# Layer-norm roots by a power on GpSimd in place of Newton steps, a joint root at the end of layer 2, and scaling of a pair placed behind other work

### What is the reference?

```python
def _layernorm(x, axis=-1, eps=1e-05):
    m = jnp.mean(x, axis=axis, keepdims=True)
    v = jnp.var(x, axis=axis, keepdims=True)
    return (x - m) / jnp.sqrt(v + eps)

x = x + jnp.tanh(g_xattn[0]) * L0_attention(_layernorm(x), ctx)    # 16 heads, 64 keys
x = x + jnp.tanh(g_ffn[0])   * L0_experts(_layernorm(x))           # top 1 of 8
x = x + jnp.tanh(g_xattn[1]) * L1_attention(_layernorm(x), ctx)    # one head
x = x + jnp.tanh(g_ffn[1])   * L1_adapter(_layernorm(x))
x = x + jnp.tanh(g_xattn[2]) * L2_attention(_layernorm(x), ctx)    # 16 heads
x = x + jnp.tanh(g_ffn[2])   * L2_low_rank(_layernorm(x))
x = x + jnp.tanh(g_xattn[3]) * L3_attention(_layernorm(x), ctx)
x = x + jnp.tanh(g_ffn[3])   * L3_experts(_layernorm(x))           # top 2 of 8

def _ln(x, g, b):
    return (x - mean(x)) * rsqrt(var(x) + 1e-05) * g + b

def L3_attention(xx, ee):
    x = _ln(xx, ln1_g, ln1_b)        # directly on the output of _layernorm
    x = x + mha_1(x, x)              # norms lnx, lny, ln3 inside; MLP with gelu
    x = _ln(x, ln2_g, ln2_b)
    return x + mha_2(x, ee)
```

### What was edited?

`root` on GpSimd is now one addition of EPS and one `tensor_tensor` with `ALU.pow` and an exponent tile of -0.5. All stages named above use it; `newton_root` is gone. At the end of layer 2 (`twice=True`) the root is that of the norm and of the norm on its result together, (v (1 + EPS) + EPS^2)^-0.5, and the first of the two norms in `l3p` leaves the kernel. In `l1a`, `l1f` and `l3p` a pair is scaled one step later in VectorE's list, behind another pair's work. The adds on GpSimd are interleaved with the roots.

```diff
--- before.py
+++ after.py
@@ -116,25 +116,6 @@
     return ap.rearrange("(c p) -> p c", p=P)
 
 
-def newton_root(eng, drain, var, v, t, y):
-
-    eng.tensor_scalar(v, var, EPS, None, ALU.add)
-    drain()
-    eng.tensor_scalar(y.bitcast(I32), v.bitcast(I32), -0.5, NEWTON_SEED, ALU.mult, ALU.add)
-    drain()
-    for step in range(3):
-        eng.tensor_tensor(t, y, y, ALU.mult)
-        drain()
-        eng.tensor_tensor(t, t, v, ALU.mult)
-        drain()
-        eng.tensor_scalar(t, t, -0.5, 1.5, ALU.mult, ALU.add)
-        drain()
-        last = eng.tensor_tensor(y, t, y, ALU.mult)
-        if step < 2:
-            drain()
-    return last
-
-
 def vector_root(nc, dve, var, h, t, y):
 
     nc.vector.tensor_scalar(t, var, EPS, None, ALU.add)
@@ -151,7 +132,7 @@
         dve.drain()
 
 
-def layer_norm(core, ctx, sem, name, on_vector=False, two_pairs=False):
+def layer_norm(core, ctx, sem, name, on_vector=False, two_pairs=False, twice=False):
 
 
 
@@ -197,7 +178,15 @@
         pool.wait_ge(measured, j + 1)
         if j >= 2:
             pool.wait_ge(normalised, j - 1)
-        newton_root(nc.gpsimd, pool.drain, mv[:, j % 2, :, 1], v[:, 0:2], t[:, 0:2], rs[:, j % 2, :]).then_inc(rooted, 1)
+        p = 2 * (j % 2)
+        if j == 0:
+            nc.gpsimd.memset(t[:, :], -0.5)
+        if twice:
+            nc.gpsimd.tensor_scalar(v[:, p:p + 2], mv[:, j % 2, :, 1], 1.0 + EPS, EPS * EPS, ALU.mult, ALU.add)
+        else:
+            nc.gpsimd.tensor_scalar(v[:, p:p + 2], mv[:, j % 2, :, 1], EPS, None, ALU.add)
+        pool.drain()
+        nc.gpsimd.tensor_tensor(rs[:, j % 2, :], v[:, p:p + 2], t[:, 0:2], ALU.pow).then_inc(rooted, 1)
 
     def normalise(dve, j, src, dst):
 
@@ -1944,7 +1933,7 @@
         probs_ready, probs_turned, probs_stored = sem("probs_ready"), sem("probs_turned"), sem("probs_stored")
         out_ready, out_added = sem("out_ready"), sem("out_added")
         (norm_measure, norm_root, norm_normalise, norm_turn, norm_store,
-         norm_stored) = layer_norm(core, ctx, sem, "l1a_norm", on_vector=True, two_pairs=True)
+         norm_stored) = layer_norm(core, ctx, sem, "l1a_norm")
         bq_wide = sb("bq_wide", [P, DC, P])
         keys_t, values = sb("keys_t", [P, DC, BK]), sb("values", [P, D])
         fold_q, score_bias = sb("fold_q", [P, DC, BK]), sb("score_bias", [P, BK])
@@ -1964,6 +1953,8 @@
             @block.gpsimd
             def _(pool):
                 nc.gpsimd.memset(ex[:, :, :, :, :], 0.0).then_inc(zeroed, 1)
+                for j in range(PAIRS):
+                    norm_root(pool, j)
 
             @block.tensor
             def _(pe):
@@ -2057,6 +2048,8 @@
                 dve.wait_ge(fold_stored, 2)
                 dve.wait_ge(zeroed, 1)
                 for j in range(PAIRS + 4):
+                    if 3 <= j <= PAIRS + 2:
+                        norm_normalise(dve, j - 3, tiles_of(core["x"]), tiles_of(core["xn"]))
                     if 1 <= j <= PAIRS:
                         k = j - 1
                         dve.wait_ge(exped, k + 1)
@@ -2087,7 +2080,6 @@
                                                        ALU.add).then_inc(out_added, 1)
                         dve.drain()
                         norm_measure(dve, k, tiles_of(core["x"]))
-                        norm_normalise(dve, k, tiles_of(core["x"]), tiles_of(core["xn"]))
         clear_semaphores()
 
 
@@ -2130,7 +2122,7 @@
         const_made, bias_added = sem("const_made"), sem("bias_added")
         hid_ready, hid_stored, out_ready, out_added = sem("hid_ready"), sem("hid_stored"), sem("out_ready"), sem("out_added")
         (norm_measure, norm_root, norm_normalise, norm_turn, norm_store,
-         norm_stored) = layer_norm(core, ctx, sem, "l1f_norm", on_vector=True, two_pairs=True)
+         norm_stored) = layer_norm(core, ctx, sem, "l1f_norm")
         base_t = sb("base_t", [P, DC, D])
         inv = sb("inv", [E, 3, D])
         inv_t = sb("inv_t", [P, 3, DC, E])
@@ -2214,12 +2206,19 @@
                         gather(conv[:, b, c, :], conv_rows, where[:, c, b:b + 1], E * D)
                         gather(down[:, b, c, 0:R], down_rows, where[:, c, b:b + 1], E * D)
                     gather(up[:, b, :], up_rows, where[0:R, 2, b:b + 1], E * R)
-                pool.wait_ge(const_made, 1)
-                for j in range(PAIRS):
+                def add_bias(j):
                     for u in range(2):
                         i = 2 * j + u
                         last = nc.gpsimd.tensor_tensor(core["x"][:, i, :], core["x"][:, i, :], const[:, j // (PAIRS // B), :], ALU.add)
                     last.then_inc(bias_added, 1)
+
+                pool.wait_ge(const_made, 1)
+                for j in range(3):
+                    add_bias(j)
+                for j in range(PAIRS):
+                    norm_root(pool, j)
+                    if j + 3 < PAIRS:
+                        add_bias(j + 3)
 
             @block.tensor
             def _(pe):
@@ -2425,7 +2425,7 @@
         p_ready, p_stored, hid_ready, hid_stored = sem("p_ready"), sem("p_stored"), sem("hid_ready"), sem("hid_stored")
         q_ready, q_stored, out_ready, out_added = sem("q_ready"), sem("q_stored"), sem("out_ready"), sem("out_added")
         (norm_measure, norm_root, norm_normalise, norm_turn, norm_store,
-         norm_stored) = layer_norm(core, ctx, sem, "l2f_norm", on_vector=True)
+         norm_stored) = layer_norm(core, ctx, sem, "l2f_norm", twice=True)
         pr = sb("pr", [P, 2, PAIR])
         ht = sb("ht", [P, 2, FC, PAIR])
         qr = sb("qr", [P, 2, PAIR])
@@ -2623,10 +2625,8 @@
         mid_made, low_made = sem("mid_made"), sem("low_made")
         v_ready, v_stored = sem("v_ready"), sem("v_stored")
         sent = [sem("sent0"), sem("sent1")]
-        (norm1_measure, norm1_root, norm1_normalise, norm1_turn, norm1_store,
-         norm1_stored) = layer_norm(core, ctx, sem, "l3p_norm1", on_vector=True)
         (norm2_measure, norm2_root, norm2_normalise, norm2_turn, norm2_store,
-         norm2_stored) = layer_norm(core, ctx, sem, "l3p_norm2", on_vector=True)
+         norm2_stored) = layer_norm(core, ctx, sem, "l3p_norm2")
         yt = sb("yt", [P, DC, T])
 
         places = [entry[1][1][kind][n][:, 2 * h:2 * h + 2, :].rearrange("p r n -> p (r n)").rearrange("p (m n) -> p m n", n=512)
@@ -2670,7 +2670,11 @@
 
             @block.gpsimd
             def _(pool):
+                norm2_root(pool, 0)
+                norm2_root(pool, 1)
                 for k in range(PAIRS):
+                    if k + 2 < PAIRS:
+                        norm2_root(pool, k + 2)
                     for m in range(2 * BANKS):
                         pool.wait_ge(mid_made, 2 * BANKS * k + m + 1)
                         nc.gpsimd.tensor_tensor(parts[k % 2][2][:, m, :], rest[:, m, :], parts[k % 2][1][:, m, :],
@@ -2746,19 +2750,30 @@
                                                    parts[k % 2][0][:, m, :], ALU.mult, ALU.subtract).then_inc(rest_made, 1)
 
                 dve.wait_ge(weights_in, weights_total)
-                def both_norms(j):
-                    norm1_measure(dve, j, tiles_of(core["xn"]))
-                    norm1_normalise(dve, j, tiles_of(core["xn"]), tiles_of(x1))
-                    affine_rows(nc, dve, x1[:, 2 * j:2 * j + 2, :], ln1)
+
+                def affine_and_measure(j):
+                    pair = x1[:, 2 * j:2 * j + 2, :]
+                    nc.vector.tensor_tensor(pair, core["xn"][:, 2 * j:2 * j + 2, :],
+                                            ln1[:, 0, :].unsqueeze(1).to_broadcast([P, 2, D]), ALU.mult)
+                    dve.drain()
+                    nc.vector.tensor_tensor(pair, pair, ln1[:, 1, :].unsqueeze(1).to_broadcast([P, 2, D]), ALU.add)
+                    dve.drain()
                     norm2_measure(dve, j, tiles_of(x1))
+
+                def scale_rows(j):
                     norm2_normalise(dve, j, tiles_of(x1), tiles_of(core["xn"]))
 
-                both_norms(0)
-                both_norms(1)
+                affine_and_measure(0)
+                affine_and_measure(1)
+                scale_rows(0)
+                scale_rows(1)
                 for k in range(PAIRS):
                     if k + 2 < PAIRS:
-                        both_norms(k + 2)
-                    for m in range(2 * BANKS):
+                        affine_and_measure(k + 2)
+                    remainder(k, 0)
+                    if k + 2 < PAIRS:
+                        scale_rows(k + 2)
+                    for m in range(1, 2 * BANKS):
                         remainder(k, m)
         clear_semaphores()
 
@@ -3061,12 +3076,12 @@
             bias_added, front_ready, front_added = sem("bias_added"), sem("front_ready"), sem("front_added")
             heads_in = [sem(f"heads_in{j}") for j in range(PAIRS)]
             (norm0_measure, norm0_root, norm0_normalise, norm0_turn, norm0_store,
-             norm0_stored) = layer_norm(core, ctx, sem, name + "_norm0", on_vector=True)
```

(41 more changed lines are left out.)

### What did one profiled run look like?

One profiled execution on the slowest core, in us unless ns is written; L12 is line 12 of the kernel. 1 busy time (PEld: TensorE's weight loads), 2 busy tenths in 40 slices (PEclk: granted clock), 3 DMA queues, 4 the chain that ended last, 5 costly groups with the idle time before them and its releaser, 6 DMA issues. The chain is left out here.

```text
span 2410.8 us, 35435 instructions
## 1 busy us (share of the span) xinstructions
PE 2003.7 (83%) x12041; PEld 1505.4 (62%) x12105; DVE 1345.0 (56%) x3335; ACT 938.4 (39%) x1866; POOL 497.4 (21%) x1078
## 2 busy tenths in 40 slices
PE   5992893456877486999999989969979789999998
PEld 4671782444444264666666657855558578888897
DVE  4871005624872774888888865867726563223332
ACT  4220221122334244888888862323333242222232
POOL 0223003030112022222222222110250021222222
PEclk9996995658997798999999999989989899999999
DMA  2004441000002049333333313020000144555585
GB/s 91 1 1 147 141 135 47 1 27 15 1 1 31 1 119 243 87 89 88 89 89 89 89 36 95 1 56 11 1 14 1 35 151 157 173 174 164 162 280 176
DMA packets 163857, 199.28 MB, mean 83 GB/s; under 512 B 41446, under 2 KB 132004, under 8 KB 157537
## 3 DMA queue, kind: packets, MB, share of 16 engines
q1 hardware_dynamic: 152912, 181.64, 25.7%
q0 software_dynamic: 10048, 15.34, 2.8%
q10 hardware_dynamic: 720, 0.07, 0.0%
HBM read 162.38 MB, written 36.77 MB: 83 GB/s over the span
## 5 line engine op out<-in xcount | busy, mean ns | idle before, releaser
L2994 DVE TENSOR_REDUCE l3s_mx<-banks 128x1 f32<-128x1024 f32 x256 | 308.4, 1215 | 30.3 <-PE banks L2893 29.6
L1608 PE MATMUL banks<-l3f_xrt,l3f_w 128*128 128x256 f32 (+1 forms) x1536 | 275.5, 340 | 1.5 <-issue 1.5
L1608 PEld LDWEIGHTS banks<-l3f_xrt,l3f_w 128*128 128x128 f32 x1536 | 248.3, 191 | 26.7 <-issue 1.7
L2893 PE MATMUL banks<-l_stack 128*128 128x512 bf16 x960 | 250.1, 383 | 15.3 <-PEq L44 12.5
L1893 DVE TENSOR_SCALAR l3f_sg<-banks 128x256 f32<-128x256 f32 (+1 forms) x192 | 71.9, 375 | 280.4 <-PE banks L1608 280.4
L222 PE MATMUL banks<-ident,xn_tokens 128*128 128x128 f32 x320 | 64.2, 336 | 172.2 <-DVE xn_tokens L211 146.9
L222 PEld LDWEIGHTS banks<-ident,xn_tokens 128*128 128x128 f32 x320 | 45.6, 170 | 195.8 <-DVE xn_tokens L211 125.4
L2985 ACT ACTIVATE x_features<-banks,l3s_mx 128x1024 f32<-128x1024 f32 x128 | 142.4, 1113 | 25.5 <-DVE l3s_mx L2994 24.1
L2893 PEld LDWEIGHTS banks<-l_stack 128*128 128x128 bf16 x1024 | 100.6, 98 | 80.8 <-issue 16.4
L1675 ACT ACTIVATE l3f_sg<-l3f_sg 128x256 f32<-128x256 f32 (+1 forms) x192 | 72.3, 377 | 201.8 <-DVE l3f_sg L1893 201.8
L2985 ACT ACTIVATE xn_tokens<-banks,l3s_mx 128x1024 f32<-128x1024 f32 x128 | 142.4, 1113 | 19.2 <-DVE l3s_mx L2994 19.1
(11 more groups left out here) (570 smaller groups left out, 3799.8 us busy)
## 6 DMA issues: line engine op xcount, KB each, us to landing
l3f_w<-in_L_ffn_gate_up_w_dram SPq DMA_DIRECT2D x24, 2048.0 KB, 8.3
l3f_w<-in_L_ffn_down_w_dram SPq DMA_DIRECT2D x24, 1024.0 KB, 7.3
l0f_w<-in_L_ffn_W_dram SPq DMA_DIRECT2D x16, 1024.0 KB, 5.6
l_stack<-l_q_part SPq DMA_DIRECT2D x64, 256.0 KB, 6.1
l_stack<-l_k_part SPq DMA_DIRECT2D x64, 256.0 KB, 11.7
l_q_part<-l_stack SPq DMA_DIRECT2D x24, 256.0 KB, 3.1
l_k_part<-l_stack SPq DMA_DIRECT2D x24, 256.0 KB, 3.7
l_values<-l3p_vs SPq DMA_DIRECT2D x16, 256.0 KB, 3.7
```

What stands on the lines that cost most here:

```text
L1608: last = nc.tensor.matmul(ps[:, f % 4, h * PAIR:h * PAIR + size(t)], w1_sb[:, p, dc, h * FF + f * P:h * FF + (f + 1) * P], xrt[:, p, dc, 0 ...
L2893: last = nc.tensor.matmul(ps[:, 2 * (v % SCORES) + h, :], stack[p][0][s][:, r, si * P:(si + 1) * P], stack[p][1][s][:, r, h * 512:(h + 1) ...
L2994: nc.vector.tensor_reduce(mx[:, v % RING:v % RING + 1], ps[:, 2 * (v % SCORES):2 * (v % SCORES) + 2, :].rearrange("p a n -> p (a n)"), AX_ ...
```

### What were the times without the change?

| what | before |
|---|---|
| time, median of 3 | 2416.69 us |
| profiled execution, its own time | 2412.36 us |
| its span | 2410.8 us, 35435 instructions |
| TensorE (PE) busy | 2003.7 us, 83% |
| VectorE (DVE) busy | 1345.0 us, 56% |
| ScalarE (ACT) busy | 938.4 us, 39% |
| GpSimd (POOL) busy | 497.4 us, 21% |
| mean granted TensorE clock | 0.915 of full speed |
| DMA in the slice from 904 to 964 us | 243 GB/s, busy share 0.9 |

### What did the forecast say?

No single engine was taken to bound the touched parts; VectorE bounds layer 3's projection, TensorE the MLP stages except their tails. Gains 25 + 9 + 8 + 11 + 3 + 13 = 69 us, less 9, gave 2357 us, range 2332 to 2382.

### Did it help?

Change in run time: -3.9%.

The changed kernel takes 2321.51 us, the median of 4 runs (2320.41 to 2322.54), against 2415.53 us of the kernel before on the same chip (2411.15 to 2417.02): a ratio of 0.9614, 95% interval 0.9597 to 0.963, or 94 us less. The forecast was 2357 us with a range of 2332 to 2382, so the direction was right and the gain was half as large again as forecast.

The account below looks back on a forecast made before the run.

Parts of the forecast that it names:

- The wide attentions: Three wide attentions: the power shortens nine 3.9 us waits by some 3 us each, about half on the path: 13 us.
- The 9 us taken off for stores and handovers: Whole kernel: 9 us deducted from the 69 us sum of gains for stores to memory and new handovers.
- the estimate of TensorE's time a pair: Projection of layer 3: TensorE needs as much as 11.3 us a pair with values and transposes.
- 28 were forecast ahead of the deduction: Low-rank stage and projection of layer 3 together: 28 us, with 3 from the low-rank stage and 25 from the projection.
- 3 + 7 were forecast: Low-rank stage gives 3 us; the two pairs that open the projection of layer 3 give 7 us.
- 18 were: Projection of layer 3: 2.6 us for each of seven pairs, 18 us.
- The estimated round of 1.2 us: A round over GpSimd takes 1.2 us, estimated from small GpSimd operations of 0.2 us with handovers.
- The adapter: Adapter of layer 1: same form as the one-head attention, where TensorE stands still and VectorE loses roots: 8 us.
- The attention with one head: One-head attention: TensorE stands still 6.27 us every second pair; VectorE loses 10.7 us in four double pairs: 9 us counted.
- the tails of the MLP stages: Ends of both MLP stages: roots on VectorE keep TensorE waiting 9.89 us; each tail gives 5 to 6 us, 11 together.
- the projection's passing from VectorE to TensorE: Projection of layer 3: VectorE, the bound before, loses about 7.3 us a pair and falls below TensorE.
- The strongest way to a slower kernel: A GpSimd power costs 7 us; 20 of 72 roots on the path cost 86 us, giving 2478 us; chance of slower 0.03.

### Why was the prediction right about the side and wrong about the size?

**The main cause of the measured 94 us: the root became short.** A round over GpSimd, from the variance to VectorE's scaling, takes 1.20 us with the power, in which the power itself is 0.71 us. Before it was 4.78 us by Newton steps on GpSimd and 2.68 us on VectorE. The changed kernel with Newton steps put back on GpSimd, and its places and order kept, took 2519 us: 198 us over the changed kernel and 105 us over the one before. So moving the roots to GpSimd and reordering lose without the short root. Two parts of the 94 us were isolated: the power alone in the three wide attentions (those with 16 heads) gave 28.8 us, and the joint root for two norms in a row, which saves a measuring, a root and a scaling a pair, 17.6 us.

The rest, some 47 us, is read from stage times in the two traces, whose spans differ by 89.8 us: 15.7 us in the adapter, 14.3 in the two MLP stages, and 16.5 in the low-rank stage and the projection (32.9 us less the 16.4 that the joint root is worth there), against 1.8 us lost in the attention with one head. In these stages the roots stood in VectorE's list before. How much of their gain comes from the power and how much from leaving that list is open: neither the power on VectorE, nor Newton steps kept on VectorE in the new order, was tried.

**The wide attentions: forecast 13 us, measured 28.8.** This step failed worst. The prediction took 3 us off each of nine waits and then put only half of that on the path. With the power put into these three stages alone, VectorE's waiting fell by 28.1 us and the time by 28.8: all of it was on the path. Eight of the nine waits stood at the last two or three pairs of a stage, where TensorE had little other work left and ended up waiting for the scaling. The end of one of these stages, two rows before and two after:

```profile
741.30 0.74 DVE L211 TENSOR_SCALAR xn_tokens<-x_tokens,l2a_norm_mv,l2a_norm_rs 128x256 f32<-128x256 f32 x2 [4.78 <-POOL l2a_norm_rs L132]
742.14 1.09 PE L222 MATMUL banks<-ident,xn_tokens 128*128 128x128 f32 x4 [6.45 <-DVE xn_tokens L211]
```

```profile
709.98 0.74 DVE L200 TENSOR_SCALAR xn_tokens<-x_tokens,l2a_norm_mv,l2a_norm_rs 128x256 f32<-128x256 f32 x2 [1.20 <-POOL l2a_norm_rs L189]
710.81 0.63 PE L211 MATMUL banks<-ident,xn_tokens 128*128 128x128 f32 x4 [3.29 <-DVE xn_tokens L200]
```

No row supported the factor of a half.

**The 9 us taken off for stores and handovers: too much.** The transfers to memory do hold the projection at its end: ScalarE waited 13.88 us for one of them, and TensorE paused 7.03 us ahead of the last pair, where it had paused 0.92 us before. But the estimate of TensorE's time a pair was 11.3 us where it is 10.78, and the low-rank stage and the projection together gave 32.9 us, that pause included, where 28 were forecast ahead of the deduction. The surplus lies at the front: up to the projection's first product the two gave 16.9 us (from 94.1 to 77.2) where 3 + 7 were forecast, and the pairs behind it 16.0 us where 18 were. The estimated round of 1.2 us already held its handovers, and it came out at 1.20.

**The adapter: forecast 8 us, measured 15.7.** The mechanism was right and the size was off. TensorE's waits for the scaling fell by 9.7 us, from 12.7 to 3.0. The granted TensorE clock over the pairs rose with it, from 0.90 before (531.9 to 581.9 us) to 0.96 after (524.5 to 561.2 us), means of stretches at 1.2 and at 2.4 GHz; before, the products behind a pause of 3.87 us took 1.86 us for four, at a granted clock of 0.64, where they take 1.03 at full speed. Of the rest, 2.4 us lie in the part ahead of the pairs, which the change does not touch and in which the same products sped up earlier, for a cause that stays open. With each pair scaled at once, the stage took 85.9 us in place of 79.8, so the new order is worth about 6 us of it, which the prediction had not priced; the whole kernel was only 4.2 us longer.

**The attention with one head: forecast 9 us, measured none.** The prediction took four Newton roots, 10.7 us, out of VectorE's list and put nothing for what comes in their place. Each of them had served two pairs at once, and now every pair has a round of its own: eight exposed waits, 10.0 us in all. The change was meant to put another pair's work between a root and its scaling, and in this stage it does not. The scaling stands at the head of a step, but the pair it scales is the one measured last in the step ahead, so no work lies between. With this stage put back as it was the kernel took 2322.7 us against 2321.5. With the scaling moved behind the next pair's sums and centring it took 2306.8 us and the stage 63.5 us, 12.3 under the kernel before: that is what the forecast gain would have needed.

**Right as forecast:** the round of 1.2 us; the tails of the MLP stages, 3.9 and 6.6 us shorter where 5 to 6 each were forecast; and the projection's passing from VectorE to TensorE. In the first MLP the prediction had TensorE as the bound ahead of the tail. That was not quite so: five of its transposes waited 0.16 to 0.94 us for the scaling, 2.2 us in all, waits that are gone after, and the part ahead of the tail gave 5.3 us together with a shorter opening. The strongest way to a slower kernel, a power of 7 us, did not come about, but the run with roots of 4.8 us shows that the danger was real and even undercounted.

### What carries over to other kernels?

A wait that the trace puts between two engines, with the next engine idle behind it, counted in full here; a factor for what may be hidden needs a row that shows the hiding. A small operation handed to another engine pays when its whole round is shorter than the work it replaces, or when other work really lies between asking and using: look at which pair each end of a step handles, as the last pair measured and the first pair scaled may be the same one. Count how many pairs one serial root serves before its removal is priced, and price what takes its place.

### What did the runs show of the hardware beyond what was expected?

A power of 128x2 elements on GpSimd takes 0.71 us, less than four of its small multiplications of 0.19 us; three Newton steps need 13 such operations behind the addition.

VectorE's scaling takes twice as long beside an add of GpSimd. In the first MLP after the change, from the timeline of all engines:

```profile
1446.36 0.71 POOL L189 TENSOR_TENSOR l3m_norm_rs<-l3m_norm_v,l3m_norm_t 128x2 f32<-128x2 f32 x1
1447.04 1.46 POOL L3112 TENSOR_TENSOR l_xo<-l_x,weights 128x256 f32<-128x256 f32 x2
1447.11 1.54 DVE L200 TENSOR_SCALAR xn_tokens<-l_xo,l3m_norm_mv,l3m_norm_rs 128x256 f32<-128x256 f32 x2 [1.20 <-POOL l3m_norm_rs L189]
```

Two tiles take 1.54 us there and 0.73 to 0.74 where GpSimd is idle; the median of this group went from 0.41 to 0.81 us a tile. The new order on GpSimd, a root and at once an add, puts them side by side at every pair. The Trainium skill, SBUF — State Buffer, section "Who interferes with whom", has VectorE in a two-port mode and GpSimd take one shared pair of ports for a whole instruction, the later one waiting; the trace agrees in that the add starts 0.07 us ahead and keeps its time, 1.46 us for two, while the scaling takes twice its own. Whether it costs time here was not tried.

A stage that no edit touched moved by up to 2 us: with the power in the wide attentions alone, the one-head attention took 77.7 us in place of 75.8 and the adapter 93.4 in place of 95.5. Differences of that size between stages of two traces carry no cause.
